# A routed two-expert layer ahead of a grid stencil: slot 0's start reordered, and 30 unread products on TensorE

**Trace summary.** One profiled execution on the slowest core, in us unless ns is written; L12 is line 12 of the kernel. 1 busy time (PEld: TensorE's weight loads), 2 busy tenths in 40 slices (PEclk: granted clock), 3 DMA queues, 4 the chain that ended last, 5 costly groups with the idle time before them and its releaser, 6 DMA issues.

```text
span 356.3 us, 6562 instructions
## 1 busy us (share of the span) xinstructions
PE 304.0 (85%) x1963; PEld 264.1 (74%) x1963; DVE 285.2 (80%) x523; ACT 252.6 (71%) x465; POOL 160.7 (45%) x136
## 2 busy tenths in 40 slices
PE   1759133899999999999999999999999988467886
PEld 0648123899999999999999999999999978122334
DVE  4896773598899889988888988998898893299991
ACT  1688213796997899699699979969978870188421
POOL 2566306144345445543533554554354413287650
PEclk9999655899999999999999999999999999699999
DMA  7904355886677787766867886776784500596832
GB/s 270 379 7 127 110 225 168 312 265 218 213 256 264 269 278 254 263 198 244 281 205 261 266 294 208 247 242 224 229 266 152 158 3 30 171 300 118 179 103 77
DMA packets 49860, 74.27 MB, mean 208 GB/s; under 512 B 3349, under 2 KB 40751, under 8 KB 49712
## 3 DMA queue, kind: packets, MB, share of 16 engines
q1 hardware_dynamic: 45104, 62.29, 53.5%
q0 software_dynamic: 4368, 11.54, 10.6%
q10 hardware_dynamic: 368, 0.20, 0.2%
HBM read 63.51 MB, written 9.31 MB: 204 GB/s over the span
## 4 chain that ended last, share of the span: by engine, by line
PE 72%; DVE 13%; DMA 6%; ACT 3%; issue 3%; POOL 1%; SPq 1%; DVEq 0%; POOLq 0%; ACTq 0%
PE psum L1005 24%; PE psum L1032 19%; PE psum L1034 10%; PE psum L998 5%; PE psum L974 2%; PE psum L1000 2%; PE psum L1027 2%; DMA t_y<-y_rows 2%; PE psum L1069 1%; DMA x_sb<-t_y 1%; PE psum L913 1%; PE psum L924 1%; DMA x_sb<-in_x_dram 1%; PE psum L1068 1%; DVE t_d1b2f L1540 1%
## 5 line engine op out<-in xcount | busy, mean ns | idle before, releaser
L798 POOL DMA_INDIRECT gathered<-h_rows,src_cur x40 | 64.9, 1622 | 123.1 <-DVE src_cur L1336 103.3
L1032 PE MATMUL psum<-w_split,hid 128*128 128x512 f32 x296 | 106.7, 403 | 1.4 <-DVE y_sb L1388 1.4
L1005 PE MATMUL psum<-slot_h,w_split 128*128 128x256 f32 x768 | 97.4, 287 | 2.3 <-DVE slot_h L1353 1.5
L1005 PEld LDWEIGHTS psum<-slot_h,w_split 128*128 128x128 f32 x768 | 95.4, 195 | 3.5 <-issue 2.9
L1034 PE MATMUL psum<-w_split,hid 128*128 128x256 f32 x296 | 82.8, 280 | 0.0
L1347 DVE TENSOR_TENSOR w_split<-raw_b,w_split 128x2048 fp32r<-128x2048 f32 x23 | 52.7, 2292 | 19.6 <-ACT w_split L622 19.6
L1032 PEld LDWEIGHTS psum<-w_split,hid 128*128 128x128 f32 x296 | 55.6, 188 | 14.1 <-issue 1.7
L654 ACT ACTIVATE hid<-relu 128x512 fp32r<-128x512 f32 (+1 forms) x92 | 51.0, 590 | 16.4 <-DVE relu L1359 16.4
L811 POOL DMA_INDIRECT y_rows<-y_sb,dst_cur x39 | 48.7, 1249 | 28.6 <-issue 11.6
L645 ACT ACTIVATE relu<-psum,b_cur 128x256 f32<-128x256 f32 x128 | 53.6, 490 | 10.8 <-PE psum L1005 9.0
L1341 DVE TENSOR_TENSOR w_split<-raw_a,w_split 128x2048 fp32r<-128x2048 f32 x23 | 52.6, 2285 | 8.8 <-DMA gathered<-h_rows,src_cur 5.9
(11 more groups left out here) (184 smaller groups left out, 395.3 us busy)
## 6 DMA issues: line engine op xcount, KB each, us to landing
raw_a<-in_L_cond_exp_w_dram SPq DMA_DIRECT2D x23, 1024.0 KB, 6.2
raw_b<-in_L_cond_exp_w_dram SPq DMA_DIRECT2D x23, 1024.0 KB, 5.6
t_y<-y_rows SPq DMA_DIRECT2D x6, 512.0 KB, 8.4
x_sb<-in_x_dram SPq DMA_DIRECT2D x4, 512.0 KB, 6.7
h_rows<-h_tok SPq DMA_DIRECT2D x16, 128.0 KB, 2.2
x_sb<-t_y POOLq DMA_DIRECT2D x4, 512.0 KB, 4.8
out_dram<-t_out SPq DMA_DIRECT2D x3, 512.0 KB, 3.0
b_all<-in_L_cond_exp_b_dram SPq DMA_DIRECT2D x1, 1024.0 KB, 10.4
```

What stands on the lines that cost most here:

```text
L798: pool.indirect_dma_start(out=gathered[:, par, t, :], out_offset=None, in_=h_rows, in_offset=bass.IndirectOffsetOnAxis(ap=src_cur[:, par, ...
L1005: last = pe.matmul(banks[bank][:, ST * (blk % 2):ST * (blk % 2) + rows], w_split[:, 0, par, w, at:at + P], slot_h[:, par, h, k, 0:rows], s ...
L1032: pe.matmul(out.rearrange("p (w d) -> p w d", w=2), hid[:, par, 0, blk, P * t:P * t + P], w_split[:, 1, par, :, D * blk:D * blk + D], star ...
```

**Old kernel.**

| what | value |
|---|---|
| time, median of 3 runs (lowest to highest) | 357.83 us (357.82 to 358.08) |
| time of the profiled execution | 356.3 us (its span) |
| TensorE busy, share of the span | 304.0 us, 85% |
| VectorE / ScalarE / GpSimd busy | 285.2 / 252.6 / 160.7 us |
| chain that ended last: TensorE / VectorE / DMA | 72% / 13% / 6% |
| granted TensorE clock, 30 to 36 us | 1.00 |
| granted TensorE clock, 36 to 42 us, then 42 to 63 us | 0.70, then 0.50 |
| granted TensorE clock, 63 to 66 us, then 66 to 280 us | 0.55, then 1.00 |
| TensorE busy, 42 to 48 / 48 to 54 / 54 to 57 us | 0.23 of 6 / 2.80 of 6 / 0.00 of 3 us |

**Task.**

```python
mu, var = x.mean(-1, keepdims=True), x.var(-1, keepdims=True)
h = (x - mu) * rsqrt(var + 1e-5) * ln_g + ln_b               # (8, 256, 256) float32
h = (h - h.mean(1)) * rsqrt(h.var(1) + 1e-8) * gamma + beta  # gamma, beta from a small style network
probs = softmax(h.reshape(-1, 256) @ router_w)               # 8 experts
gates, idx = top_k(probs, 2); gates = gates / gates.sum(-1, keepdims=True)
hid  = relu(einsum('nd,edf->nef', h_flat, exp_w1) + exp_b1)  # 256 -> 1024
eout = einsum('nef,efd->ned', hid, exp_w2) + exp_b2          # 1024 -> 256
f = x + einsum('ned,ne->nd', eout, combine).reshape(x.shape) # combine holds the two gates
df = -(grad(A0*f, 1) + grad(A1*f, 2)) + 0.5*(grad2(B0*f, 1) + grad2(B1*f, 2) + mixed(B2*f))
return maximum(f + df * dt[:, None, None], 0)
```

**Patch.** GpSimd issues slot 1's gathers as well before it gives `first_sent`, and VectorE no longer waits for slot 1's rows before it splits slot 1's first weights. ScalarE splits slot 1's rows before slot 0's second weights. Slot 0's layer 1 becomes a function of its own: first the 16 high by high products of all eight blocks, which need only the high parts, then the 32 products with a low part, with the turn of slot 1 again in the middle. The routing product moves to another bank. TensorE takes 16 products of 512 columns that nothing reads ahead of the routing product, and 14 behind it.

```diff
@@ ScalarE, step(k, m)
                 if k == 0:
+                    split_h(1, None)
                     split_w2(0, None)
-                    split_h(1, None)
@@ GpSimd
             for k in range(FIRST):
                 gather(k, None)
-                if k == 0:
+                if k == 1:
                     pool.memset(sent[:, :], 0.0).then_inc(first_sent, 1)
@@ TensorE, around the routing product
+            def keep_warm(v, n):
+
+                for _ in range(n):
+                    pe.matmul(banks[6][:, :], ones_bf[:, :], v, start=True, stop=True)
+
+            pe.wait_ge(iota_ok, 4)
+            keep_warm(row_of[:, 0:512 // (TOPK * NJ), :].rearrange("p l t -> p (l t)"), 16)
             pe.wait_ge(tok_ok, 1)
             for t in range(TOPK * NJ):
                 if t % CHUNK == 0:
                     pe.wait_ge(ohrow_ok, t // CHUNK + 1)
-                last = pe.matmul(banks[1][:, 128:128 + NC], oh_row[:, :, t], tok[:, :, t],
+                last = pe.matmul(banks[7][:, 0:NC], oh_row[:, :, t], tok[:, :, t],
                                  start=(t == 0), stop=(t == TOPK * NJ - 1))
             last.then_inc(perm_mm, 1)
+            keep_warm(oh_row[:, 0:512 // (TOPK * NJ), :].rearrange("p l t -> p (l t)"), 14)
@@ TensorE, slot 0's layer 1
+            def first_layer1():
+                pe.wait_ge(w1_hi, 1)
+                pe.wait_ge(h_hi, 1)
+                for blk in range(FB):
+                    own = banks[blk // 2][:, ST * (blk % 2):ST * (blk % 2) + ST]
+                    for k in range(KD):
+                        at = (k * FB + blk) * P
+                        pe.matmul(own, w_split[:, 0, 0, 0, at:at + P], slot_h[:, 0, 0, k, :],
+                                  start=(blk % 2 == 0 and k == 0), stop=False, skip_group_check=True)
+                pe.wait_ge(h_lo, 1)
+                pe.wait_ge(w1_lo, 1)
+                for blk in range(FB):
+                    if blk == FB // 2:
+                        turn(1, None)
+                    own = banks[blk // 2][:, ST * (blk % 2):ST * (blk % 2) + ST]
+                    for w, h in PARTS[1:]:
+                        for k in range(KD):
+                            at = (k * FB + blk) * P
+                            last = pe.matmul(own, w_split[:, 0, 0, w, at:at + P], slot_h[:, 0, h, k, :], start=False,
+                                             stop=(w == 1 and k == KD - 1), skip_group_check=True)
+                    if blk % 2:
+                        last.then_inc(l1_done, 1)
...
-            layer1(0, None)
+            first_layer1()
@@ VectorE
-            num = banks[1][:, 128:128 + NC]
+            num = banks[7][:, 0:NC]
...
             dve.wait_ge(first_sent, 1)
             low_w1(0, None)
             low_h(0, None)
-            dve.wait_ge(rows_in[1], moved(1, None))
             low_w1(1, None)
```

More of the change, by code:

```diff
@@ L988, in layer1 @@
                     bank = blk // 2
-                    if j == 0 and blk == FB // 2:
-                        turn(1, None)
-                    if blk % 2 == 0 and j >= 1:
+                    if blk % 2 == 0:
                         pe.wait_ge(relu_ok, BANKS * s + bank - 3)
```

**Estimate beforehand.** TensorE, without a gap from slot 1's layer 1 on, was taken to bound the kernel. Slot 1 starting near 66.9 us instead of 70.25 removes 3.4 us from 357.83 us: 354.4 us, range 353.0 to 356.2.

**After the run.** The kernel needs nearly the same time, 0.32% more.

The changed kernel takes 358.98 us (median of 11 runs, 358.42 to 360.89), against 357.83 us before (median of 11 runs). The ratio is 1.0032, 95% interval 1.0017 to 1.0047: slower, by about 1.1 us. The span of the profiled execution is 356.8 us against 356.3; it is one of the fastest (the spans of the 11 runs go from 356.6 to 359.1), so the two traces show only 0.5 us of the loss.

What follows compares the result with a forecast made beforehand.

Steps and rivals of the forecast that it cites:

- the 3.4 us: Whole gain forecast at the kernel's end, from slot 1's layer 1 starting near 66.9 us instead of 70.25.
- the estimate of the reordered path: Slot 0's layer 1: high products end near 61 to 63 us, turn near 63.5, then about 3.2 us of splits.
- The gathers went as forecast: Slot 1's gathers on GpSimd: issued about 2 us earlier, so its rows should land near 62 to 64 us.
- near 61: Forecast time in us at which VectorE's two splits in slot 0 end.
- The strongest slower way: Clock low, 16 unread products delay routing 2 us, 14 delay slot 0's turn likewise, gathers queue: about 359.5 us; slower 0.05.

**Why the prediction was wrong.**

The prediction was 354.4 us (353.0 to 356.2), faster than the 357.83 us of before; the kernel took 358.98 us, 0.32% slower. Two steps failed: the unread products were not free, and a lead at the start of slot 1 is not carried to the end.

**The main cause of the loss is the 16 unread products ahead of the routing product.** With these 16 alone taken out of the changed kernel, all else kept, it took 356.26 us, 0.9962 of the kernel before; with them 1.0032. The difference, 0.70%, is about 2.5 us. Put into the kernel before with the 14 others and nothing else, the 30 cost 0.67%. The traces show two parts of it. First, the routing: the 16 products take 6.24 us, nearly all at the low clock, and start only at 44.87 us, behind an earlier product that waits for VectorE; TensorE's idle time there was 4.88 us before. The routing product (the one-hot product that gives the lists of rows) begins behind them, 1.97 us after VectorE began its one-hot operands (50.95 against 48.98 us); before it was 0.83 us (48.92 against 48.09). So the lists of rows come 9.55 us after the sum that names each slot's expert (`e_sum`), instead of 8.47 us: 1.1 us late. Second, the clock: it is high too early. In the changed kernel it is 1.00 while TensorE waits for the rows (0.54 us busy of 3 from 57 to 60 us) and 0.57 from 60 to 63 us; slot 0's 16 high products take 3.46 us there. Without the first 16 the clock rises later, between 54 and 57 us, is 1.00 for those products, and they take 2.15 us, 1.3 us less. Together that is 2.4 us at the end of these products. How much of each part arrives at the end was not separated, and the traces show only some of the 2.5 us there: counted from the routing's first step, TensorE's last turn comes 251.18 us behind it in the changed kernel, 250.14 without the 16 products, and 251.63 before. The rest stands in the medians alone.

The Trainium skill, "TensorE: Matmul & The Clock Gate", in its section "The HAM clock gate (the "warmup" mystery)", says that "the default state is throttled, and activity releases the throttle". The traces agree: the clock rose as the 16 unread products ended, from 0.50 (49 to 50 us) to 1.00 (51 to 52 us). They also show it lost again before it was used: TensorE did nothing from 56.75 to 59.46 us, and from 60 to 63 us the clock was 0.57. The same section of the Trainium skill says that the number of products at the low clock varies from run to run; here the first 24 products of slot 0 took 5.46 us before and 4.40 us in a kernel whose instructions up to there are the same.

Step by step, as the prediction put it:

- "The unread products run in TensorE's idle time; I count nothing for them but the clock, with up to 0.5 us either way at the routing product." This step failed first: TensorE is idle there, but 16 products in order ahead of the routing product, 6.24 us, outlast the 4.88 us of idle time. In place of 0.5 us at most, 1.1 us was lost at the lists, and by the medians 2.5 us at the end.
- "The start of slot 1 to carry to the end almost one for one", read from TensorE being busy for 160.00 of 160 us. This step failed on its own. Without the 30 unread products TensorE started slot 1 1.38 us earlier (68.87 against 70.25), yet the time was 0.9990 of before, with 1.0 inside the interval. The lead was 1.48 us at the turn of slot 3 and 0.04 us at slot 5: between the two TensorE waited 0.76 us for VectorE's sum of slot 0 and 0.27 us for VectorE's part of split rows. VectorE stands there behind ScalarE, which is busy without a gap (6.00 of 6, then 8.00 of 8 us) from 66 to 80 us. That ScalarE's work has no slack in this stretch was shown by a dose, in the kernel before with ScalarE's two splits exchanged: one more split of 1.91 us on ScalarE, behind the split that slot 1 needs, moved TensorE's start of slot 1 by 0.41 us and the end by 1.7 us. This step alone would have put the time outside the forecast: with all 30 products gone the kernel took 357.45 us, and the interval of its ratio (0.9979 to 1.0001) leaves at most 0.8 of the 3.4 us.
- "Slot 1 starts near 66.9 instead of 70.25." In the changed kernel it was 69.24. With the first 16 products away it was 66.84, and slot 1's turn on the way there 63.70 (forecast 63.5): the estimate of the reordered path was right for a kernel whose lists are on time and whose clock is high. Even there only 1.13 us of the 3.41 us lead was left at TensorE's last turn in the trace: ScalarE came to slot 1 only 1.72 us earlier than before, then waited 0.70 us for slot 2's weights from HBM, and TensorE waited 1.5 us for the sum of slot 0.
- The gathers went as forecast: slot 1's first took 0.95 us instead of 3.01 once VectorE's split was behind it. The Trainium skill, "SBUF — State Buffer", section "Who interferes with whom", says that a VectorE instruction with two inputs in SBUF contends with a GpSimd instruction that reads SBUF; these two durations agree. But it buys nothing that these runs resolve: without the unread products, with order of products, splits and gathers all changed, the ratio was 0.9990, with the gathers left as before 0.9992. It has a price, too, that the prediction left out: VectorE's split of slot 0's weights now waits for four gathers, so slot 0's low parts were ready at 63.27 us and not "near 61". TensorE's slow high products hid that here.
- The reordering of slot 0 has a price that the prediction left out: no block is done until the second pass. Without the unread products ScalarE's first relus start at 64.68 us against 63.12 before, so work that had stood in ScalarE's idle time joins its unbroken stretch, and ScalarE comes to slot 1 at 72.45 us instead of 72.14, though the routing's first step was 0.22 us earlier in that trace.
- The strongest slower way, 359.5 us, named the right mechanism, 16 products holding back the routing, and put 2 us on it where 1.1 us was measured. Its other parts were wrong: the 14 behind it ended 2.7 us before the rows came and delayed nothing, and the gathers did not queue behind weight splits. That its time lies near the 358.98 us is in part luck. Its chance of 0.05 was too small.

What stays open: whether the 14 products alone are worth something. The changed kernel with only them took 0.9962 (0.9943 to 0.9981), the one with none 0.9990 (0.9979 to 1.0001); the intervals just touch. The kernel before with the 14 alone was not tried, and neither was the changed kernel with the 16 alone.

**What to carry to other kernels.**

Products that nothing reads, put in to raise the clock, are free only if they end before TensorE's next real operand is there, at the clock that they themselves run at. In these traces they also had to end close to the work that was to have the high clock: 0.7 us ahead of it the clock stayed, 2.7 us ahead of it, it was lost. A busy share of 100% on one engine says that the others keep up, not that they could keep up with an earlier start: before a lead is carried to the end, look at the slack of each engine that feeds the stretch. When work is reordered for one engine, see when its first finished piece comes, since that starts the next engine.

**What the runs showed of the hardware.**

- The 32 products of the routing, 39 columns each, took 2.80 us at the granted clock 0.50 and 2.78 us in the changed kernel, where it was 1.00 from 51 to 53.7 us: the clock bought nothing there. Before, they began 0.83 us behind the start of VectorE's one-hot operands (2.49 us in all); after, 1.97 us behind it. What bounds them was not tested.
- The clock can fall again around the start of short work: in the changed kernel TensorE was idle for 2.71 us, the four turns at 59.46 us took 0.66 us at the high clock, and the 16 products that began 0.8 us after them ran at 216 ns each (3.46 us), against 134 ns (2.15 us) where 14 unread products had ended only 0.7 us before the turns.
- VectorE's first step of the routing differed by 1.1 us between profiles of kernels whose code is equal up to there (36.41 to 37.53 us), as much as the whole measured change. Single traces have to be compared from a common point behind it, and the verdict left to many runs.
